# Second accumulator banks, DMA-turned feed-forward operands and a reordered opening in a fused cross-attention and ternary feed-forward kernel

## The edit

The keys-and-values and the queries get a second bank each, used by turns (`b_kvs`, `b_qs`), and the scale sums move to other banks. In the feed-forward gate and up products go through three pairs of banks; the quantised x (from tile 2) and hidden (up to tile 6) are turned by DMA in place of TensorE and a ScalarE copy; the hidden's rounding to integers goes from VectorE to GpSimd for tiles 1 to 5; the loops are unrolled; the result of a tile is taken a step later; the down product follows all four gate products of a step. In the prologue and the first units the splits of the next tile come earlier in each engine's list, and weight loads and sums are moved. The core of the diff:

```diff
-        b_fsum = b_up[:, 1, 0:3]
-        b_xqt, b_xqt_first = (b[:, 0:HID // 2].bitcast(BF16) for b in (b_s, b_pt))
+        b_kvs, b_qs = (b_up[:, 1, :], b_kv), (b_pt, b_q)
+        b_pairs = ((b_kv, b_up[:, 0, :]), (b_q, b_up[:, 1, :]), (b_pt, b_s))
-        b_wstat = b_pt[:, 0:4]
+        b_wstats = (b_ot[:, 0:4],) + (b_up[:, 0, TILES:TILES + 4],) * (GROUPS - 1)
...
+            def turn_x(t):
+                sp.wait_ge(x_int_done, t + 1)
+                sp.wait_ge(gu_mm, 4 * (t - 1))
+                sp.dma_start_transpose(xqt[:, t % 2, :, :], xq[:, t % 2, :]).then_inc(xqt_in[t % 2], 16)
+            def turn_h(t):
+                if t in H_ON_DVE:
+                    sp.wait_ge(h_int_done, H_ON_DVE.index(t) + 1)
+                else:
+                    sp.wait_ge(h_pool_done, t)
+                need(sp, d_mm, t - 1)
+                sp.dma_start_transpose(hqt[:, t % 2, :, :], hq[:, t % 2, :]).then_inc(hqt_in[t % 2], 16)
+            for t in range(1, TILES + 3):
+                if t + 1 < TILES:
+                    turn_x(t + 1)
+                if t < TILES:
+                    turn_h(t - 1)
+                if t >= 3:
+                    store(t - 3)
...
             # ScalarE, prologue
+            split_lat(1)
             split_w(0, 2)
             split_w(0, 3)
             split_w(0, 4)
-            split_lat(1)
+            split_ctx(1)
             squares_k_high_v(0)
-            split_ctx(1)
             c_squares(2)
             c_squares(3)
             squares_q(0)
+            w_squares(0, 5)
             split_lat(2)
...
             # VectorE, opening units
             for n in range(1, OPENING):
                 norm_q(n - 1)
+                if tile_at(n + 1) is not None:
+                    split_ctx(tile_at(n + 1))
+                if tile_at(n + 2) is not None:
+                    norm_lat(tile_at(n + 2))
+                if chain_in(n):
+                    w_sums(*chain_in(n))
                 if n >= 4:
                     low_ot(n - 4)
                 if n >= 2:
                     row_max(n - 2)
                 norm_k(n)
                 low_v(n)
-                if tile_at(n + 1) is not None:
-                    split_ctx(tile_at(n + 1))
-                if tile_at(n + 2) is not None:
-                    norm_lat(tile_at(n + 2))
...
             # TensorE
             def kv_rows(n):
-                need(pe, v_lo_done, n)
+                need(pe, v_lo_done, n - 1)
             def queries(n):
-                need(pe, qn_done, n)
+                need(pe, qn_done, n - 1)
...
             def ff_step(t, i):
-                    gate_up(t, i, 0)
-                    gate_up(t, i, 1)
-                    down(t - 2, i)
-                    gate_up(t, i, 2)
-                    transpose_x(t + 1, 1 - i)
-                    gate_up(t, i, 3)
-                    transpose_h(t - 1, 1 - i)
+                if t < TILES:
+                    for c in range(4):
+                        gate_up(t, i, c)
+                if t >= 2:
+                    down(t - 2, i)
```

More of the change, by code:

```diff
@@ L80 @@
 EPS_ROOT = (HD * RMS_EPS) ** 0.5 / LIFT
+H_DEQS = (slice(10, 11), slice(13, 14))
 X_MAX, X_SCALE, X_INV, X_DEQ, X_DEQ_G, X_DEQ_U = slice(0, 1), slice(1, 2), slice(3, 4), slice(4, 6), slice(4, 5), slice(5, 6)
-H_MAX, H_SCALE, H_INV, H_DEQ, H_MAX_A, H_MAX_B = (slice(i, i + 1) for i in (6, 7, 9, 10, 11, 12))
+H_MAX, H_SCALE, H_INV, H_MAX_A, H_MAX_B = (slice(i, i + 1) for i in (6, 7, 9, 11, 12))
 def abs_in_unit(n):
@@ L332, in scaled, with pair, used_by @@
             return chain_no(g, part) + 1
+        def pair(t, c):
+            return b_pairs[c % 2 if t == 0 else (4 * (t - 1) + c) % len(b_pairs)]
+        def used_by(t, c):
+            k = 4 * t + c
+            return 0 if k == 6 else k - 1 if k < 6 else k - 2
         def ctx_set(t):
@@ L430, in _ @@
                 load_w(0, i)
+            for i in range(3):
+                load_w(1, i)
             turn_lat(1)
@@ L440, in _ @@
                             load_w(g + 1, i)
-                    for i in {1: (1, 2), 2: (3, 4), 3: (5, 6), 4: (7,)}.get(n, ()):
+                    for i in {1: (3, 4), 2: (5,), 3: (6,), 4: (7,)}.get(n, ()):
                         load_w(1, i)
+                if n and tile_at(n + 2) is not None:
+                    turn_lat(tile_at(n + 2))
                 turn_k(n)
+                if n == 0:
+                    turn_lat(2)
                 for a in abs_in_unit(n + 1):
@@ L460, in _, with store @@
             turn_p(UNITS - 1)
[L462 to L471, removed]
+            def store(t):
+                sp.wait_ge(res_done, t + 1)
+                sp.dma_start(out[t * P:(t + 1) * P, :], res[:, t % 2, :]).then_inc(out_done[t % 2], 16)
+            def turn_x(t):
[12 more added lines that the diff above has]
+                    turn_x(t + 1)
+                if t == 1:
+                    sp.wait_ge(pad_done, 1)
+                if t < TILES:
+                    turn_h(t - 1)
+                if t >= 3:
+                    store(t - 3)
             for i in range(2):
@@ L586, in _, with int_h @@
                     low_p(n - 2)
[L587 to L590, removed]
+            def int_h(t, i):
+                pool.wait_ge(h_rounded, t + 1)
+                if t >= 2:
+                    pool.wait_ge(hqt_in[i], 16 * (t // 2))
+                pool.tensor_tensor(hq[:, i, 0:FF], hid[:, i, :], magic_col[:, :].to_broadcast([P, FF]), ALU.subtract).then_inc(h_pool_done, 1)
+            for t in range(2, 4):
+                x_power(t, t % 2)
+            for t in range(2, TILES):
+                if t + 2 < TILES:
+                    x_power(t + 2, t % 2)
+                if t < TILES - 1:
+                    int_h(t - 1, 1 - t % 2)
         @block.scalar
@@ L709, in copy_xqt @@
                 act.wait_ge(xqt_mm, t + 1)
[L710 to L711 removed]
+                act.activation(xqt[:, i, :, :].rearrange("p k r -> p (k r)"), b_xqt, ACT.Copy).then_inc(xqt_done, 1)
             def silu(t, i, c):
@@ L716, in silu @@
                     act.wait_ge(x_deq_done, t + 1)
-                if not (isinstance(t, int) and 4 * t + c < 2):
+                if 4 * t + c >= 2:
                     act.wait_ge(h_done, 4 * t + (c - 1))
-                act.activation(gated[:, c % 2, :], (b_kv, b_q)[c % 2][:, 0:GUN], ACT.Silu,
+                act.activation(gated[:, c % 2, :], pair(t, c)[0][:, 0:GUN], ACT.Silu,
                                scale=fq[:, i, X_DEQ_G]).then_inc(silu_done, 1)
@@ L742, in last_copy_hqt @@
             def last_copy_hqt():
+                last = hqt[:, 1, :, :].rearrange("p c r -> p (c r)")
                 b = LAST_PARTS[1]
-                act.wait_ge(hqt_mm, TILES)
-                act.activation(hqt[:, 1, 0:b[0] * P], b_pt[:, 0:b[0] * P // 2].bitcast(BF16), ACT.Copy).then_inc(hqt_done, 1)
-                act.wait_ge(hqt_mm, TILES + 1)
+                act.wait_ge(hqt_mm, 1)
+                act.activation(last[:, 0:b[0] * P], b_pt[:, 0:b[0] * P // 2].bitcast(BF16), ACT.Copy).then_inc(hqt_done, 1)
+                act.wait_ge(hqt_mm, 2)
                 full = len(b) - 1
-                act.activation(hqt[:, 1, b[0] * P:b[-1] * P], b_ot[:, 0:full * P // 2].bitcast(BF16), ACT.Copy)
-                act.activation(hqt[0:FFL, 1, b[-1] * P:FFC * P], b_ot[0:FFL, full * P // 2:(full + 1) * P // 2].bitcast(BF16),
+                act.activation(last[:, b[0] * P:b[-1] * P], b_ot[:, 0:full * P // 2].bitcast(BF16), ACT.Copy)
+                act.activation(last[0:FFL, b[-1] * P:FFC * P], b_ot[0:FFL, full * P // 2:(full + 1) * P // 2].bitcast(BF16),
                                ACT.Copy).then_inc(hqt_done, 1)
             def ff_step(t, i):
[L753 to L756, removed]
+                if t < TILES:
                     silu(t, i, 0)
-                if not peeled or t + 1 < TILES:
+                if t + 1 < TILES:
                     round_x(t + 1, 1 - i)
-                if not peeled or t < TILES:
+                if t < TILES:
                     silu(t, i, 1)
@@ L763, in ff_step @@
                     silu(t, i, 2)
[L764 to L768, removed]
+                if t + 2 < TILES:
                     x_norm(t + 2, i)
-                if not peeled or t < TILES:
+                if t < TILES:
                     silu(t, i, 3)
-                if peeled and t + 2 < TILES:
-                    x_norm(t + 2, i)
-                if peeled and t == TILES:
+                if t == TILES:
                     last_round_h()
@@ L797, in _ @@
                     high_ot(n - 4)
+                if n > 1 and tile_at(n + 1) is not None:
+                    split_ctx(tile_at(n + 1))
                 squares_k_high_v(n)
-                if tile_at(n + 1) is not None:
-                    split_ctx(tile_at(n + 1))
+                if n == 1:
+                    split_ctx(2)
+                    w_squares(0, 6)
+                    w_squares(0, 7)
```

(102 more changed lines are left out.)

148 lines of the change are left out of this document (63 added, 85 removed).

## The program it belongs to

```python
def xattn(latents, context, Wq, Wk, Wv, Wo, q_norm_w, k_norm_w):    # 32 heads of 128, 8 K/V heads
    kv = concatenate([context, latents], axis=1)                    # 128 rows a sequence
    q, k, v = latents @ Wq, kv @ Wk, kv @ Wv                        # split into heads
    q, k = rms_norm(q, q_norm_w), rms_norm(k, k_norm_w)
    probs = softmax(q @ k.T / sqrt(128))                            # 4 query heads share a K/V head
    return (probs @ v) @ Wo

def ffn(x, w_gate, w_up, w_down):                                   # hidden width 1376
    # act_quant: per row to int8 levels by 127 / max|x|; weight_quant: ternary by mean|w|
    gate = silu(bitlinear(x, w_gate)); up = bitlinear(x, w_up)
    return bitlinear(gate * up, w_down)

x = x + xattn(layernorm(x), ctx, ...)
x = x + ffn(layernorm(x), ...)
```

## The kernel as it stood

| what | value |
|---|---|
| device time, median of 3 runs (range) | 702.14 us (701.63 to 702.41) |
| profiled execution: its own time, its span | 702.16 us, 700.4 us |
| TensorE / VectorE / ScalarE / GpSimd busy, share of the span | 96% / 83% / 71% / 55% |
| first keys product of the first unit, and of the third (timeline) | 12.97 us, 35.05 us |
| TensorE's waits up to 60 us for the turned latents (`kvt<-xs`) | 1.5 us and 0.7 us |
| products in the feed-forward: 4 of 344 columns, start to start | 0.58 us |
| VectorE, hidden to integers (`hq<-hid`, 128x1376), mean | 876 ns |
| ScalarE, copies of the turned hidden (`hqt`), three | 1019, 389 and 276 ns |
| ScalarE, copy of the turned x (`xqt<-b_s`) | 588 ns |
| GpSimd, low part of the queries (`qs<-qn,qs`, 128x512), mean | 1156 ns |
| DMA transposes `kt<-ks`, `pt<-ps`, issue to landing, median | 3.3 us, 3.1 us |

### One profiled run, no edit

How to read it: one execution, slowest core, us unless ns; L and a number is a source line. 1 busy time by engine, 2 the same in 40 slices (tenths; PEclk the granted TensorE clock), 3 DMA queues, 4 the chain that set the end, 5 groups by cost and what they waited for, 6 DMA issues and landing times.

```text
span 700.4 us, 15171 instructions
## 1 busy us (share of the span) xinstructions
PE 672.2 (96%) x4843; PEld 438.2 (63%) x4843; DVE 584.3 (83%) x1359; ACT 499.2 (71%) x1868; POOL 388.0 (55%) x528
## 2 busy tenths in 40 slices
PE   7687999999999999999999999999999999989996
PEld 6464566666666666666666666666666666655663
DVE  6888898788868886888779988999899987878985
ACT  6677667677876787678767786578676665576884
POOL 1766766555655665566655665666656665631200
PEclk9999999999999999999999999999999999999999
DMA  8588568658775787568656776589755554420011
GB/s 277 135 191 150 111 124 177 119 111 167 175 140 115 143 195 152 112 141 187 124 110 129 173 168 125 107 176 180 139 103 105 114 113 76 76 52 11 32 44 46
DMA packets 200286, 89.73 MB, mean 128 GB/s; under 512 B 182672, under 2 KB 182800, under 8 KB 200208
## 3 DMA queue, kind: packets, MB, share of 16 engines
q1 hardware_dynamic: 200208, 88.78, 60.2%
HBM read 42.60 MB, written 2.10 MB: 64 GB/s over the span
## 4 chain that ended last, share of the span: by engine, by line
PE 83%; DVE 6%; POOL 4%; issue 3%; ACT 2%; DMA 1%; SPq 0%; DVEq 0%; POOLq 0%; ACTq 0%
PE b_o L1371 7%; PE b_o L1373 7%; PE b_o L1372 7%; PE b_kv L1371 7%; PE b_kv L1373 7%; PE b_kv L1372 7%; PE b_q L1371 7%; PE b_q L1373 7%; PE b_q L1372 7%; PE b_o L1550 2%; PE b_up L1517 2%; PE b_s L1371 2%; PE b_s L1373 2%; PE b_s L1372 2%; PE b_ot L1373 2%
## 5 line engine op out<-in xcount | busy, mean ns | idle before, releaser
L662 ACT ACTIVATE prob<-b_s,s_neg,wstat 128x128 f32<-128x128 f32 x256 | 113.7, 454 | 73.3 <-DVE s_neg L973 73.3
L1371 PE MATMUL b_kv<-ws,kvt 128*128 128x256 f16 x512 | 140.4, 274 | 2.7 <-DMA kvt<-xs 1.5
L1372 PE MATMUL b_kv<-ws,kvt 128*128 128x256 f16 x512 | 140.3, 274 | 0.0
L1373 PE MATMUL b_kv<-ws,kvt 128*128 128x256 f16 x512 | 140.3, 274 | 0.0
L1371 PE MATMUL b_q<-ws,kvt 128*128 128x512 f16 x256 | 97.8, 382 | 9.4 <-DVE qn L962 8.1
L1372 PE MATMUL b_q<-ws,kvt 128*128 128x512 f16 x256 | 97.7, 381 | 0.0
L1373 PE MATMUL b_q<-ws,kvt 128*128 128x512 f16 x256 | 97.5, 381 | 0.0
L1371 PE MATMUL b_o<-ws,ot 128*128 128x512 f16 x256 | 97.0, 379 | 0.2 <-DVE ot L998 0.2
L1372 PE MATMUL b_o<-ws,ot 128*128 128x512 f16 x256 | 97.0, 379 | 0.0
L1373 PE MATMUL b_o<-ws,ot 128*128 128x512 f16 x256 | 97.0, 379 | 0.0
L549 POOL TENSOR_TENSOR qs<-qn,qs 128x512 f16<-128x512 f32 x64 | 74.0, 1156 | 39.9 <-DVE qs L967 39.9
(11 more groups left out here) (173 smaller groups left out, 1758.2 us busy)
## 6 DMA issues: line engine op xcount, KB each, us to landing
f_raw<-w_ffn SPq DMA_DIRECT2D x48, 352.0 KB, 3.5
w_raw<-w_attn SPq DMA_DIRECT2D x32, 336.0 KB, 3.8
w_raw<-w_attn SPq DMA_DIRECT2D x16, 352.0 KB, 3.8
w_raw<-w_attn SPq DMA_DIRECT2D x16, 256.0 KB, 3.1
acc<-x SPq DMA_DIRECT2D x8, 256.0 KB, 3.5
ctx_raw<-ctx_t SPq DMA_DIRECT2D x8, 256.0 KB, 4.1
qt<-qs SPq DMA_TRANSPOSE x128, 2.7
y<-res SPq DMA_DIRECT2D x8, 256.0 KB, 2.0
```

Of the source, the lines that this page charges most:

```text
L662: e = act.activation(prob[:, i, :], b_s[:, i * P:(i + 1) * P], ACT.Exp, bias=s_neg[:, i:i + 1], scale=s_scale, accum_out=p_sum[:, i:i + 1])
L1371: pe.matmul(dst, hi, rhi, start=first, stop=False)
L1372: pe.matmul(dst, hi, rlo, start=False, stop=False)
L1373: return pe.matmul(dst, lo, rhi, start=False, stop=last)
```

## A guess before measuring

The prediction took TensorE to bound the kernel, but not everywhere. It summed 6 + 5 - 1.5 + 1 = 10.5 us off 702.14, giving 691.5 us, between 684 and 699.

## Measured

The kernel now needs 0.71% less time.

| what | before | after |
|---|---|---|
| device time, median | 702.0 us | 696.69 us (696.41 to 697.5) |
| ratio to before, 95% interval | | 0.9929 (0.9911 to 0.9946) |
| profiled execution: its own time, its span | 702.16, 700.4 us | 696.87, 695.1 us |
| keys product of unit 1, 3, 4, 6, 11 starts (unit 1 is the first) | 12.97, 35.05, 44.85, 69.99, 118.76 us | 13.65, 32.55, 40.42, 69.36, 117.08 us |
| scores of the last unit start | 621.67 us | 619.69 us |

By the ratio the change is faster by 5.0 us (between 3.8 and 6.2). The two traces stand 1.98 us apart at the last unit's scores (621.67 - 619.69) and 5.3 us apart at the end: about 2 us come from the opening, 3.3 from the feed-forward. The table shows how little of the opening's lead lasts: 2.50 us at the third unit, 4.43 at the fourth, 0.63 at the sixth, 1.68 at the eleventh.

A forecast was written before the change was run, and what follows sets the result against it.

The forecast's parts named there:

- TensorE sets the middle: From 300 to 500 us TensorE is busy without a gap, so second banks can give nothing there.
- 5 us for the transposes over six steps: Feed-forward: 11 hidden and 4 x transposes leave TensorE, 0.84 us a step, 5 us over six steps.
- 1.5 us for a tight x turn: Feed-forward: gate_up needs the turned x about 3 us after int_x, so 1.5 us is given back.
- slow case: Turns land 1.5 us late in six steps; new order stalls VectorE in the opening 6 us more: about 705; slower 0.06.
- 1 us for the down product moved behind the last gate products: Last feed-forward step: the 2.38 us down product moves behind the gate products, starting the final chain sooner, 1 us.
- 6 us for the opening: Opening: of some 11 us of TensorE waits and filler in 22, 6 us come off, VectorE's work staying.
- splits ahead of the maximum and of the keys: Opening: earlier splits shorten TensorE's waits other than norm_q's, such as 2.8 us for a context split; within the 6 us.

The follow-up runs named there:

- the kernel with fillers: The changed kernel with filler matmuls added in three of TensorE's idle places (12, 22 and 22); measured ratio 0.9930, 697.1 us.

## Afterwards

### Why the prediction was wrong in size and right in direction

The main cause of the measured gain is that TensorE lost work in the feed-forward. It was busy throughout there, and the 15 transposes of a step left it: a step went from 7.91 to 7.04 us, and the feed-forward half alone, in an otherwise unchanged kernel, took 3.4 of the 5.0 us off (ratio 0.9951 against 0.9929 for the whole change). The prediction failed in the opening: it counted 6 us there, and about 1.6 to 2.0 came.

- **TensorE sets the middle, so second banks give nothing there: right.** From 300 to 500 us it is busy all 200 us in both kernels.
- **5 us for the transposes over six steps, less 1.5 us for a tight x turn: right, and a little high.** Steps without a wait lose 0.87 us each (0.84 forecast). The turned x cost two waits, of 0.80 and 0.2 us, and two waits that were not forecast came: 0.85 us once for a bank that VectorE had not yet read, and about 0.5 us at the first down product, whose turned hidden landed at 643.59 us, behind the gate products. In sum 2.9 us came off before the last gate product (a lead of 7.30 us there, less the 1.98 brought from the opening and the 2.38 us of the down product that moved behind it), for 3.5 forecast. GpSimd rounds the hidden in 2.48 us, not the 3.1 estimated, and no down product waits for a hidden that it rounded. The forecast's slow case had each turn landing 1.5 us late; one did: the turned x behind the 0.80 us wait landed 3.8 us after its issue, the other five 2.3 to 2.4. In the trace of the kernel with fillers the same one took 2.4 us and TensorE did not wait for it; why it varies was not tested.
- **1 us for the down product moved behind the last gate products: not there.** From the last gate product to the end it takes 14.4 us instead of 12.4, 2.0 us more, so of the 2.38 us product that was moved there only 0.4 us disappeared in the chain, because the last down product but one waits 1.8 us for its turned hidden. Starting that transpose earlier, by rounding the tile's hidden sooner, left the time at 697.2 against 697.0 us: the read-out of the single down bank, behind the last tile's maximum, ended a wait of the same length.
- **6 us for the opening: the step that failed.** The prediction counted TensorE's waits and filler, saw that VectorE was busy 18 of 20 us from 40 to 60, and still took half of the loss as recoverable, with VectorE's work unchanged. The whole change gained 1.6 us over the feed-forward half alone (698.6 - 697.0, intervals that overlap), and 1.98 us in the two traces at the last unit's scores. Two things were missed.

First, taking away one buffer conflict does not take away the wait, if the engine that ends it is nearly full. TensorE's wait for the normed queries went (8.1 us in all before the change), and it stood instead at the small scale sums that VectorE feeds, until the same moment: 62.49 us in the fifth unit, where the queries had begun at 62.54. Second banks under the old order took 699.6 us, against 698.6 without them. With VectorE's low part of five context splits computed twice (5.6 us more in the trace) the time rose by 4.1 us; with filler products on TensorE that held its clock at 1.00 from 20 to 80 us it did not move.

Second, VectorE's time did not stay the same under the new order. From 20 to 80 us it was busy 55.25 us against 49.95, partly with work taken ahead, partly because its instructions got longer. The splits put directly behind the cast of the queries ran beside GpSimd's subtraction and took 1.77 us instead of 0.99; the maximum's scaling, pushed behind the split, fell twice on another subtraction and took 1.21 us each time, where alone it takes 0.23. Up to 120 us the splits took 11.2 us against 7.7 before, and the scaling 3.8 against 2.9. So the new order did fill VectorE's own waits, which fell by 5.4 us from 20 to 100 us (9.6 to 4.2), but much of that went into these instructions, which grew by 4.4 us. The prediction had this as the start of its slow case, in which the new order stalls VectorE, and gave it no term in its sum. This part of the change cost more than the opening gained: with the split of the next tile moved behind the row maximum and everything else kept, the kernel took 693.7 us, 3.3 us less, and with the split moved ahead of the queries' norming 695.1 us, the latter within the noise of the changed kernel's 697.0. So the prediction's step that splits ahead of the maximum and of the keys shorten TensorE's other waits had the wrong sign for the maximum. An opening with the split behind it gains 4.9 us over the feed-forward half alone (698.6 - 693.7), most of the 6.

The stretches at half clock were a plausible rival and fell. They are in the trace (the fifth unit's output product took 5.28 us instead of 2.75, at the lower of the two levels, 1.2 GHz, after TensorE had waited for 2.4 us and again for 0.5), but the fillers took them away from 20 to 80 us without a gain. The Trainium skill ("TensorE: Matmul & The Clock Gate", the section "Wait — 56ns, not 53.3ns?") gives 426.7 ns from one matmul of 512 columns to the next at the lower level and 215.7 at the full one; the trace agrees, with 0.43 us between these products (63.55 to 63.98) and 0.22 us at full clock.

What stays open: how the opening's gain divides between banks and order. Beside the banks the new order is worth 2.6 us (699.6 with the banks and the old order, 697.0 with both). Without the banks it took 697.8 us, between the 697.0 of the whole change and the 698.6 of the feed-forward half, with intervals of about 1 us on either side.

### What to carry to other kernels

Before counting an engine's waits as gain, look at who releases them: if that engine is nearly full (here over 90% of the stretch), expect the wait to move to the next thing taken from it. When VectorE's list is reordered, check for each moved instruction what GpSimd does at that moment, since its time is then not constant; a move of one line was worth 3.3 us here. And try to put what starts a chain on another engine (the maximum, ahead of the exponentials) before work that can fill the time of that chain; that this is part of the 3.3 us is argued here and not shown apart.

### What the runs showed of the hardware

Some VectorE instructions that start beside a GpSimd subtraction of two SBUF tensors do not end before it, small as they may be. One half of the context split (128x256) took 0.48 us in the median and 1.37 us beside GpSimd; the scaling of four columns took 0.23 us and 1.21, a cast of three columns 0.16 and 1.07. Others are not held: the row maximum, which reads only PSUM, took 0.68 us either way, and a reciprocal of four columns 0.16 to 0.18 us either way. The Trainium skill ("SBUF — State Buffer", the section "Who interferes with whom") says that a VectorE instruction with two SBUF inputs contends with a GpSimd instruction that reads SBUF, and that one in a two-port mode contends with GpSimd. The trace agrees for the split, which has two such inputs; the mode of the scaling is not shown in it. The same section of the Trainium skill says that a reduction never contends on this chip. The maximum reads PSUM alone and does not test that; the one small reduction of SBUF data (128x24) that fell inside a GpSimd subtraction agrees, with 0.17 us at 347.60 us, where the subtraction ran from 347.17 to 348.33.

In the opposite direction GpSimd lost less: its 128x512 subtraction took 1.33 us beside the split and 1.16 otherwise. In the feed-forward a DMA transpose landed 2.3 us after its issue for 128x512 and 3.5 for 128x1408 (medians; the slowest took 3.8 in both sizes), of which SyncE's queue spent 1.19 and 1.38 us on the issue.
